# First stage of a hybrid layer kernel: tile products split into halves, the short filter in another PSUM bank, the layer norm moved ahead

## The chip, the cores and the metric

One core of one Trainium2 chip runs the whole program in one launch. The metric is the device time in microseconds; the time of the kernel before is the median of three runs. One more execution was taken with a profile, and all rows below come from it.

## The reference, cut to what matters

The input is 8 sequences of 512 tokens with 128 features. The layer is a delta-rule mixer (4 heads of 32), a linear layer, a softmax attention with 16 heads, and the linear layer again, each behind a layer norm and with a residual. Only the first stage of the mixer is touched. What it computes, per sequence:

```
x = layernorm(hidden)
q, k, v = silu(causal_conv4(x @ Wq)), silu(causal_conv4(x @ Wk)), silu(causal_conv4(x @ Wv))
beta = sigmoid(x @ Wb)
q, k = l2norm(q), l2norm(k)                 # per head, later per chunk of 32 tokens:
A = tril((k*beta) @ k.T, -1);  T = inv(I + A)
u = T @ (v*beta);  w = T @ (k*beta);  attn = tril(q @ k.T)
fir_short = causal_dwconv3(v);  fir_long = causal_dwconv63(v)
```

The recurrence over the chunks, the long filter, the gate and everything else come in later stages.

## The kernel before

The first stage is `delta_phase`. It works on pairs of sequences (1024 tokens, 8 tiles of 128), 4 pairs in all, and runs a software pipeline of 6 turns, written out by `turns()`: in turn f the engines do the front of pair f (projections, k·k products, attention products, filters), the elimination that inverts the triangular matrices of pair m = f-1, and the last products u and w of pair l = f-2. Nothing is planned at run time: each engine has one hand-written order, and semaphores (`Signal`) tie them.

TensorE's order in a turn is: `turn` (transposes of the normalised x into T_PS), `project` 0 (q), `u_product(l)`, `project` 1 (k), `w_product(l)`, `project` 2 (v), `products` (k·k), `gates`, `sums`, `beta_by_heads`, `v_turn`, `attend` (k·q), `short_fir`, `reverse`. A projection with its causal convolution is 8 accumulating matmuls in the code (two sequences, four taps), which the trace shows as 16 matmuls of 128x512. The tile products (`by_heads`: u, w, k·k and k·q) are 128 calls of 32x32 with one line number, L486; the trace shows them as 256 matmuls and 256 weight loads.

PSUM holds four double banks: T_PS, PJ[0], PJ[1] and MID. MID takes the tile products. T_PS takes in turn the transposed x, the gates and the sums of squares, the transposed v, the short filter and the reversed v. So `v_turn`, `short_fir`, `reverse` and the next `turn` follow each other through one bank, each waiting for ScalarE's copy of the one before (`v_out`, `f_out`, `r_out`).

VectorE's order in a turn is: `eliminate(m)` (62 small dependent operations, L324 and L326), `turn_products(f)` (it transposes the k·k products, L330), `turn_inverse(m)`, `scale_rows(m)`, `start_inverse`, `masked(f)` (L363), `by_heads_rows(f)`, `factors(f)`, `moments(f+1)` (L300 to L305), `norm(f+1)` (L309 and L312), `q_norms(f)`, `value_factors(f)`. ScalarE does the copies, the silu and sigmoid functions and three square roots; its square root for the norm of the next pair (`norm`, L194) stands last in the turn, and `k_root`, which `value_factors` waits for, stands just ahead of it. In turn 4 there is no front: `eliminate(3)` runs, then `u_product(3)` and `w_product(3)`, and the next stage (`scan_phase`) begins when the block has ended.

Ahead of the stage `load_all` loads the weights in a block of its own; the x of the first two pairs is loaded inside the stage. TensorE waits, ahead of its first `turn`, for all weights made by VectorE (`weights`, L383 and L386).

Of the kernel before, what the change touches and what calls it, by code (L numbers as in the profile page):

```python
# [61 lines left out]
def delta_phase(nc, d, keep, S_in):  # L62
# [3 lines left out]
    with ExitStack() as ctx:  # L66
# [91 lines left out]
        def _(sp):  # L158
            def load(p):
                if p >= 2:  # L160
                    sp.wait_ge(xT_ps.sem, xT_ps.at(p - 2))
                sp.dma_start(x_in[p % 2], d["x"][:, tiles(p), :]).then_inc(x_loaded[p % 2].sem, 16)
# [10 lines left out]
            load(0)  # L173
            load(1)
# [14 lines left out]
        def _(act):  # L189
# [53 lines left out]
            def v_out(p):  # L243
                act.wait_ge(vt_ps.sem, vt_ps.at(p))
                nc.scalar.activation(v_tok[:, tiles(p), :], T_PS[:].rearrange("p a (b c) -> p (a b) c", c=H), ACT.Copy).then_inc(vt_out.sem, 1)

            def f_out(p):
                act.wait_ge(fs_ps.sem, fs_ps.at(p))
                nc.scalar.activation(fs_tok[:, tiles(p), :], T_PS[:].rearrange("p a (b c) -> p (a b) c", c=H), ACT.Copy).then_inc(fs_out.sem, 1)

            def r_out(p):
                act.wait_ge(rev_ps.sem, rev_ps.at(p))
                nc.scalar.activation(vrev[:, tiles(p), :], T_PS[:].rearrange("p a (b c) -> p (a b) c", c=H), ACT.Copy).then_inc(rev_out.sem, 1)
# [10 lines left out]
            for f, m, l in turns():  # L264
# [21 lines left out]
        @block.vector  # L286
        def _(dve):
# [9 lines left out]
            def moments(p):  # L297
                dve.wait_ge(x_loaded[p % 2].sem, x_loaded[p % 2].at(p // 2))
# [111 lines left out]
        def _(pe):  # L410
# [16 lines left out]
            def project(p, i):  # L427
                if i == 0:
                    pe.wait_ge(xT_ready.sem, xT_ready.at(p))
                    if p:  # L430
                        pe.wait_ge(silu_ready.sem, silu_ready.at(p - 1))
                elif i == 2:
                    pe.wait_ge(silu_ready.sem, silu_ready.at(p, 1))
                for s in range(PAIR):
                    for j in range(CONV):
                        last = nc.tensor.matmul(PJ[i % 2][:, s], wt[:, i, j], xT[:, s, j:j + L], start=j == 0, stop=j == CONV - 1)  # L436
                last.then_inc(proj_ps.sem, 1)
# [21 lines left out]
            def v_turn(p):  # L459
                pe.wait_ge(silu_ready.sem, silu_ready.at(p, 3))  # L460
                pe.wait_ge(root_ready.sem, root_ready.at(p))
                pe.wait_ge(beta_out.sem, beta_out.at(p))
                for t in range(PT):
                    x0 = FS - 1 + P * (t % TS)
                    last = nc.tensor.transpose(T_PS[:, t // TS, P * (t % TS):P * (t % TS) + P], vpad[:, t // TS, x0:x0 + P], ident[:])
                last.then_inc(vt_ps.sem, 1)

            def short_fir(p):
                pe.wait_ge(vt_out.sem, vt_out.at(p))
                for t in range(PT):  # L470
                    for j in range(FS):
                        x0 = j + P * (t % TS)
                        last = nc.tensor.matmul(T_PS[:, t // TS, P * (t % TS):P * (t % TS) + P], vpad[:, t // TS, x0:x0 + P], fsd[:, j], start=j == 0, stop=j == FS - 1)
                last.then_inc(fs_ps.sem, 1)

            def reverse(p):
                pe.wait_ge(fs_out.sem, fs_out.at(p))
                for s in range(PAIR):
                    last = nc.tensor.matmul(T_PS[:, s], keep["anti"][:, HP:HP + P], v_tok[:, PT * p + TS * s:PT * p + TS * s + TS, :], start=True, stop=True)
                last.then_inc(rev_ps.sem, 1)  # L480

            def by_heads(left, right):
# [1252 lines left out]
```

## Time and profile before

| | us |
|---|---|
| median of 3 runs | 1838.16 (1822.5 to 1850.45) |
| profiled execution, its own time | 1836.06 |
| span of its trace | 1834.0 |
| TensorE matmuls busy in the span | 1412.8 (77%) |
| VectorE busy in the span | 1160.5 (63%) |
| mean granted TensorE clock | 0.84 |

The time lies 2.1 us above the span of the trace. The engines' shares are averages over stages with different limits. The first stage ends at 319.8 us in the trace; the rest of the span belongs to stages that the diff leaves alone. A granted clock of 1.00 is 2.4 GHz, one of 0.50 is 1.2 GHz. Matmuls are pipelined and their ends are modelled, so groups that follow each other overlap by about 0.1 us in the rows.

### The profile page before, as it was taken

The numbers are of one execution on the slowest core, as the hardware profiler recorded it, in microseconds if no ns is written. First come the engines' busy times: TensorE is split into PE (matmuls) and PEld (weight loads), VectorE is DVE, ScalarE is ACT, GpSimd is POOL, SyncE is SP. The second block draws the span as 40 slices with busy tenths as digits, with TensorE's granted clock in tenths as the row PEclk, the third lists the DMA queues.
The fourth block names the chain that finished last, engine by engine and source line by source line (L and its number), as shares of the span: only waits on it lengthen the run. The fifth ranks groups of instructions, "written<-read, shape, count | busy, mean of one in ns | idle before, by whom it ended". The sixth has DMA issues, their size and how long they took to land. (4 is left out here: it accounts for less than half of the span.)

```text
span 1834.0 us, 46152 instructions
## 1 busy us (share of the span) xinstructions
PE 1412.8 (77%) x17288; PEld 913.8 (50%) x17288; DVE 1160.5 (63%) x2988; ACT 745.8 (41%) x1832; POOL 453.0 (25%) x539
## 2 busy tenths in 40 slices
PE   5778783874344545579989999989899899999994
PEld 3554562773133233135555555555555555555564
DVE  1565735222767656357777778768767777777765
ACT  1222220111422313145655555555555555555552
POOL 0000000110231231413433341333234133323402
PEclk8788785566656556579999999999999999999997
DMA  1000000232000000000000000000000000000001
GB/s 45 23 11 3 13 3 15 59 84 74 0 1 1 0 0 0 0 1 1 2 3 2 1 3 1 2 3 1 3 2 2 3 2 1 3 2 1 2 2 46
DMA packets 30680, 19.37 MB, mean 11 GB/s; under 512 B 18624, under 2 KB 28768, under 8 KB 30304
## 3 DMA queue, kind: packets, MB, share of 16 engines
q1 hardware_dynamic: 26304, 13.99, 3.0%
q8 instruction: 152, 2.49, 0.6%
q10 hardware_dynamic: 4128, 2.10, 0.4%
q14 instruction: 96, 0.79, 0.1%
HBM read 12.15 MB, written 2.10 MB: 8 GB/s over the span
## 5 line engine op out<-in xcount | busy, mean ns | idle before, releaser
L1359 ACT ACTIVATE Pm<-aps,nmx 128x128 f32<-128x128 f32 (+3 forms) x512 | 269.4, 526 | 127.7 <-DVE nmx L1439 126.7
L1275 POOL TENSOR_TENSOR fl_tok<-fl_tok,rb 128x512 f32<-128x512 f32 x128 | 162.8, 1272 | 615.6 <-DVE rb L1386 615.6
L1439 DVE TENSOR_REDUCE nmx<-aps 128x1 f32<-128x128 f32 (+3 forms) x512 | 246.7, 482 | 56.0 <-PE aps L1525 55.7
L1533 PE MATMUL aps<-ident,Pm 128*128 128x128 f32 x1280 | 242.5, 288 | 0.0
L1501 PE MATMUL aps<-wqkvT,azT 128*128 128x512 f32 x384 | 218.8, 654 | 23.1 <-DVE rb L1386 16.6
L1546 PE MATMUL aps<-PTs,fs_tok 128*64 128x128 f32 x2560 | 196.1, 283 | 8.5 <-ACT PTs L1334 8.1
L1546 PEld LDWEIGHTS aps<-PTs,fs_tok 128*64 128x64 f32 x2560 | 137.3, 137 | 111.4 <-issue 67.0
L1410 DVE COPY PTs<-aps 128x128 f32<-128x128 f32 (+2 forms) x384 | 159.6, 416 | 14.0 <-PE aps L1533 13.6
L1533 PEld LDWEIGHTS aps<-ident,Pm 128*128 128x128 f32 x1280 | 139.4, 142 | 44.7 <-issue 41.6
L1381 DVE TENSOR_TENSOR fl_tok<-aps,rope 128x512 f32<-128x512 f32 x128 | 87.6, 685 | 93.5 <-ACT sqb L1313 93.5
L1313 ACT ACTIVATE sqb<-aps 128x512 f32<-128x512 f32 x128 | 76.3, 596 | 145.3 <-PE aps L1501 144.2
L1291 POOL TENSOR_TENSOR fl_tok<-fl_tok,inv 128x512 f32<-128x512 f32 x128 | 128.9, 1045 | 1.3
L1496 PE MATMUL aps<-ident,fl_tok 128*128 128x128 f32 x512 | 85.9, 292 | 33.5 <-DVE kTl L1392 21.1
L1519 PE MATMUL aps<-kTh,qTh 64*128 64x128 f16 (+3 forms) x512 | 80.4, 310 | 36.7 <-issue 16.4
L1359 ACT ACTIVATION_READ_ACCUMULATOR Pm<-aps,nmx 128x1 f32 x512 | 102.6, 200 | 0.0
L436 PE MATMUL pj<-xT,wt 128*128 128x512 f32 x192 | 96.8, 666 | 4.5 <-ACT xT L198 4.5
L1501 PEld LDWEIGHTS aps<-wqkvT,azT 128*128 128x128 f32 x384 | 64.3, 210 | 44.4 <-DVE rb L1386 29.2
L1496 PEld LDWEIGHTS aps<-ident,fl_tok 128*128 128x128 f32 x512 | 57.5, 145 | 57.7 <-DVE kTl L1392 22.7
L1397 DVE TENSOR_REDUCE ss<-sqb 128x8 f32<-128x512 f32 x128 | 86.0, 672 | 0.0
L1519 PEld LDWEIGHTS aps<-kTh,qTh 64*128 64x128 f16 x512 | 24.7, 93 | 119.3 <-ACT Pm L1359 69.8
L1507 PE MATMUL aps<-ident,rs 128*64 128x128 f32 x1024 | 70.0, 279 | 13.8 <-DVE kTl L1392 6.7
L1334 ACT ACTIVATE PTs<-aps 128x512 f32<-128x512 f32 x128 | 76.2, 595 | 6.2 <-PE aps L1533 5.4
(235 smaller groups left out, 2430.7 us busy)
## 6 DMA issues: line engine op xcount, KB each, us to landing
band<-in_fir_z SPq DMA_DIRECT2D x8, 512.0 KB, 4.4
out_x<-v_tok ACTq DMA_DIRECT2D x2, 1024.0 KB, 5.1
wqkvT<-in_wqkvT SPq DMA_DIRECT2D x1, 1536.0 KB, 6.7
v_tok<-in_x SPq DMA_DIRECT2D x2, 512.0 KB, 4.0
fs_tok<-in_x SPq DMA_DIRECT2D x2, 512.0 KB, 4.9
x_all<-vrev SPq DMA_DIRECT2D x4, 256.0 KB, 3.2
x_all<-vrev SPq DMA_DIRECT2D x4, 192.0 KB, 3.6
woT<-in_woT SPq DMA_DIRECT2D x1, 512.0 KB, 7.5
```

The lines of the kernel that those rows point to most:

```text
L436: last = nc.tensor.matmul(PJ[i % 2][:, s], wt[:, i, j], xT[:, s, j:j + L], start=j == 0, stop=j == CONV - 1)
L1275: nc.gpsimd.tensor_tensor(ra[:, n], ra[:, n], rb[:, n % 2], ALU.add).then_inc(add_done.sem, 1)
L1291: nc.gpsimd.tensor_tensor(a3, a3, inv[:, n].unsqueeze(2).broadcast_to([P, HH, DH]), ALU.mult).then_inc(rope_done.sem, 1)
L1359: nc.scalar.activation(Pm[:, u % 4, 0:w], bank(u)[:, 0:w], ACT.Exp, bias=nmx[:, u % 4:u % 4 + 1], accum_out=rs[:, g % 2, a, i:i + 1]).then ...
L1381: nc.vector.tensor_tensor(ra[:, n].rearrange("p (h c) -> p h c", c=DH), Q_BANK[:].rearrange("p (h c) -> p h c", c=DH), tab[:, 0:1].broadca ...
L1410: nc.vector.tensor_copy(PT_[:, u % 4, 0:w], PT_BANK[u % 2][:, 0:w]).then_inc(pt_done[0].sem, 1)
L1439: nc.vector.tensor_reduce(nmx[:, u % 4:u % 4 + 1], bank(u)[:, 0:w], AX.X, ALU.max, negate=True).then_inc(max_done.sem, 1)
L1496: last = nc.tensor.transpose(Q_BANK[:, a * P:(a + 1) * P], ra[:, n, a * P:(a + 1) * P], ident[:])
L1501: nc.tensor.matmul(Q_BANK[:], zT[:, t * P:(t + 1) * P], K["wqkvT"][:, c0:c0 + W], start=True, stop=True).then_inc(proj.sem, 1)
L1519: nc.tensor.matmul(dst[:, 0:w], qTh[q, half, n, ts], kTh[q, half, n, 0:w], start=True, stop=False)
L1533: last = nc.tensor.transpose(PT_BANK[u % 2][:, j * P:(j + 1) * P], Pm[:, u % 4, j * P:(j + 1) * P], ident[:])
L1546: last = nc.tensor.matmul(O_BANK[g % 2][DH * a:DH * a + DH, i * P:(i + 1) * P], V[:, g // T4 % 2, j, c0:c0 + DH], PT_[:, (u + a) % 4, j * ...
```

## The change

The tile products are issued in two halves of 64 calls (one sequence each), and u and w halves stand between halves of the q and k projections. `gates` moves between the two halves of the v projection, `sums` behind it, and the k·k products move behind `sums`, with `v_turn` between their halves. `v_turn`, `reverse` and `short_fir` now share PJ[1] instead of T_PS, in the order v_turn, reverse, short_fir, so the next `turn` waits only for `root_ready` and `beta_out`. `moments(f+1)` moves ahead of `turn_products(f)`, and `norm(f+1)` ahead of `masked(f)`; ScalarE's order changes to match. The x of the first two pairs is loaded ahead of the weights, in the first block, and wqkv lies in the free end of x_all. The number of arithmetic operations is the same.

```diff
@@ scalar
                 if f is not None:
+                    sigmoid(f)
                     silu_v(f)
-                    sigmoid(f)
                     beta_copy(f)
+                    v_out(f)
                     q_root(f)
-                    v_out(f)
-                    f_out(f)
+                    if f + 1 < PAIRS:
+                        norm(f + 1)
                     r_out(f)
                     k_root(f)
-                    if f + 1 < PAIRS:
-                        norm(f + 1)
+                    f_out(f)
@@ vector
                 if f is not None:
+                    if f + 1 < PAIRS:
+                        moments(f + 1)
                     turn_products(f)
...
-                    masked(f)
                     by_heads_rows(f)
                     factors(f)
                     if f + 1 < PAIRS:
-                        moments(f + 1)
                         norm(f + 1)
+                    masked(f)
                     q_norms(f)
                     value_factors(f)
@@ tensor
             def turn(p):
                 pe.wait_ge(xn_ready.sem, xn_ready.at(p))
                 if p:
-                    pe.wait_ge(rev_out.sem, rev_out.at(p - 1))
+                    pe.wait_ge(root_ready.sem, root_ready.at(p - 1))
+                    pe.wait_ge(beta_out.sem, beta_out.at(p - 1))
...
             def v_turn(p):
                 pe.wait_ge(silu_ready.sem, silu_ready.at(p, 3))
-                pe.wait_ge(root_ready.sem, root_ready.at(p))
-                pe.wait_ge(beta_out.sem, beta_out.at(p))
...
             def short_fir(p):
-                pe.wait_ge(vt_out.sem, vt_out.at(p))
+                pe.wait_ge(rev_out.sem, rev_out.at(p))
...
             def reverse(p):
-                pe.wait_ge(fs_out.sem, fs_out.at(p))
+                pe.wait_ge(vt_out.sem, vt_out.at(p))
...
                 if f is not None:
                     turn(f)
-                    project(f, 0)
+                    project(f, 0, 0)
                 if l is not None:
-                    u_product(l)
+                    u_product(l, 0)
                 if f is not None:
-                    project(f, 1)
+                    project(f, 0, 1)
                 if l is not None:
-                    w_product(l)
+                    u_product(l, 1)
                 if f is not None:
-                    project(f, 2)
-                    products(f)
+                    project(f, 1, 0)
+                if l is not None:
+                    w_product(l, 0)
+                if f is not None:
+                    project(f, 1, 1)
+                if l is not None:
+                    w_product(l, 1)
+                if f is not None:
+                    project(f, 2, 0)
                     gates(f)
+                    project(f, 2, 1)
                     sums(f)
+                    products(f, 0)
+                    v_turn(f)
+                    products(f, 1)
                     beta_by_heads(f)
-                    v_turn(f)
-                    attend(f)
+                    reverse(f)
+                    attend(f, 0)
+                    attend(f, 1)
                     short_fir(f)
-                    reverse(f)
@@ first loads
+                    for dst, src in first:
+                        sp.dma_start(dst, src).then_inc(sem, 16)
                     for n in names:
                         sp.dma_start(keep[n][:], d[n]).then_inc(sem, 16)
...
+                         [(keep[n][:, TILES - PT:, :], d["x"][:, PT * i:PT * i + PT, :]) for i, n in enumerate(("v_tok", "fs_tok"))] + [(keep["wqkv"], d["wqkv"])])
```

## Rows read from the trace of the kernel before

**Rows 1.** Busy time and granted clock (PEclk) by stretch: turns 2 and 3, and the tail.

```profile
137.30:210.00 72.70, 56.35 (x1205) 37.60 (x1205) 38.61 (x106) 15.02 (x18) 0.00 (x0) 0.81 0.03 9
210.00:274.10 64.10, 53.93 (x1208) 36.90 (x1208) 34.01 (x80) 13.79 (x15) 0.00 (x0) 0.82 0.02 5
274.10:319.80 45.70, 14.73 (x1025) 13.32 (x1024) 25.63 (x66) 5.24 (x6) 0.38 (x3) 0.57 0.06 13
```

**Rows 2.** Timeline of the start (start us, us, engine, line, operation, idle before and releaser).

```profile
8.38 0.42 SPq L162 DMA_DIRECT2D v_tok<-in_x  x1
...
12.50 1.64 DVE L300 BATCH_NORM_STATS2 stats<-v_tok 128x6 f32<-128x128 f32 x8 [12.50 <-DMA v_tok<-in_x]
```

**Rows 3.** Timeline of TensorE in turn 2: u products, k projection, w products.

```profile
149.30 1.84 PE L486 MATMUL mid<-fl_tok,vb_ht 32*32 32x32 f32 x194
153.55 0.74 PE L486 MATMUL mid<-fl_tok,vb_ht 32*32 32x32 f32 x62 [2.41 <-issue]
154.21 8.83 PE L436 MATMUL pj<-xT,wt 128*128 128x512 f32 x16
...
166.69 0.87 PE L486 MATMUL mid<-fl_tok 32*32 32x32 f32 x78 [2.01 <-issue]
```

**Rows 4.** Timeline of TensorE at the end of turn 2.

```profile
189.18 1.94 PE L465 MATMUL t_ps<-ident,vpad 128*128 128x128 f32 x8 [1.96 <-ACT root L237]
...
196.17 6.94 PE L473 MATMUL t_ps<-fsd,vpad 128*128 128x128 f32 x48
204.22 1.98 PE L479 MATMUL t_ps<-v_tok,anti 128*128 128x512 f32 x4 [1.11 <-ACT fs_tok L249]
209.95 1.97 PE L424 MATMUL t_ps<-ident,fs_tok 128*128 128x128 f32 x8 [3.74 <-DVE fs_tok L312]
213.03 8.60 PE L436 MATMUL pj<-xT,wt 128*128 128x512 f32 x16 [1.11 <-ACT xT L198]
```

**Rows 5.** Timeline of TensorE in turn 3.

```profile
221.56 2.35 PE L486 MATMUL mid<-fl_tok,vb_ht 32*32 32x32 f32 x256
223.85 7.14 PE L436 MATMUL pj<-xT,wt 128*128 128x512 f32 x16
...
248.86 2.43 PE L442 MATMUL t_ps<-wb,xT 128*128 128x4 f32 x16
251.15 3.55 PE L448 MATMUL t_ps<-blk,d_tok 128*128 128x4 f32 x16
```

**Rows 6.** By stretch as in rows 1, shorter stretches, chosen for the clock.

```profile
72.80:75.80 3.00, 1.98 (x4) 0.68 (x4) 1.31 (x12) 0.93 (x2) 0.00 (x0) 1.00 0.00 0
79.60:86.20 6.60, 5.49 (x13) 3.02 (x14) 5.95 (x22) 2.31 (x2) 0.00 (x0) 0.50 0.37 108
110.40:118.80 8.40, 6.54 (x61) 6.42 (x60) 5.97 (x6) 1.97 (x4) 0.00 (x0) 0.50 0.00 0
154.70:157.90 3.20, 3.20 (x5) 1.35 (x4) 2.92 (x9) 0.65 (x1) 0.00 (x0) 0.50 0.02 5
224.00:230.80 6.80, 6.80 (x16) 2.79 (x16) 6.22 (x18) 0.98 (x1) 0.00 (x0) 1.00 0.01 2
```

**Rows 7.** By stretch: VectorE (the third busy column) from the k·k products on.

```profile
180.90:209.90 29.00, 20.21 (x380) 18.12 (x379) 17.11 (x42) 5.25 (x9) 0.00 (x0) 0.75 0.06 13
249.00:270.60 21.60, 17.88 (x374) 17.31 (x375) 12.65 (x16) 2.99 (x5) 0.00 (x0) 0.68 0.01 3
```

**Rows 8.** Timeline of VectorE in turn 3: `value_factors`, ahead of the elimination.

```profile
275.36 0.19 DVE L359 TENSOR_TENSOR g<-rk_ht,beta_ht 128x32 f32<-128x32 f32 x1 [4.87 <-ACT rk_ht L241]
```

**Rows 9.** Timeline of TensorE in the tail: the u products of pair 3.

```profile
303.25 1.70 PE L486 MATMUL mid<-fl_tok,vb_ht 32*32 32x32 f32 x109 [16.41 <-DVE vb_ht L341]
306.90 1.93 PE L486 MATMUL mid<-fl_tok,vb_ht 32*32 32x32 f32 x128 [1.95 <-issue]
```

**Rows 10.** Timeline of ScalarE at the end of the v projection of turn 0.

```profile
57.04 1.28 ACT L237 ACT_TABLE_LOAD   x1
...
60.70 1.02 ACT L245 ACTIVATE v_tok<-t_ps 128x1024 f32<-128x1024 f32 x1 [2.08 <-PE t_ps L465]
```

More of the change, by code:

```diff
@@ L425, in turn, with project @@
                 last.then_inc(xT_ps.sem, 1)
[L427 to L437, printed above, removed]
+            def project(p, i, s):
+                if s == 0:
+                    if i == 0:
+                        pe.wait_ge(xT_ready.sem, xT_ready.at(p))
+                        if p:
+                            pe.wait_ge(silu_ready.sem, silu_ready.at(p - 1))
+                    elif i == 1 and p:
+                        pe.wait_ge(fs_out.sem, fs_out.at(p - 1))
+                    elif i == 2:
+                        pe.wait_ge(silu_ready.sem, silu_ready.at(p, 1))
+                for j in range(CONV):
+                    last = nc.tensor.matmul(PJ[i % 2][:, s], wt[:, i, j], xT[:, s, j:j + L], start=j == 0, stop=j == CONV - 1)
+                if s == PAIR - 1:
+                    last.then_inc(proj_ps.sem, 1)
             def gates(p):
@@ L472, in short_fir @@
                         x0 = j + P * (t % TS)
-                        last = nc.tensor.matmul(T_PS[:, t // TS, P * (t % TS):P * (t % TS) + P], vpad[:, t // TS, x0:x0 + P], fsd[:, j], start=j == 0, stop=j == FS - 1)
+                        last = nc.tensor.matmul(PJ[1][:, t // TS, P * (t % TS):P * (t % TS) + P], vpad[:, t // TS, x0:x0 + P], fsd[:, j], start=j == 0, stop=j == FS - 1)
                 last.then_inc(fs_ps.sem, 1)
             def reverse(p):
-                pe.wait_ge(fs_out.sem, fs_out.at(p))
+                pe.wait_ge(vt_out.sem, vt_out.at(p))
@@ L478, in reverse, with by_heads @@
                 for s in range(PAIR):
-                    last = nc.tensor.matmul(T_PS[:, s], keep["anti"][:, HP:HP + P], v_tok[:, PT * p + TS * s:PT * p + TS * s + TS, :], start=True, stop=True)
+                    last = nc.tensor.matmul(PJ[1][:, s], keep["anti"][:, HP:HP + P], v_tok[:, PT * p + TS * s:PT * p + TS * s + TS, :], start=True, stop=True)
                 last.then_inc(rev_ps.sem, 1)
-            def by_heads(left, right):
-                for n in range(PC):
+            def by_heads(s, sem, left, right):
+                for n in range(STEPS * s, STEPS * s + STEPS):
@@ L484, in by_heads @@
                     for h in range(NH):
                         q = slice(DK * h, DK * h + DK)
-                        last = nc.tensor.matmul(MID[q, n // STEPS, CH * (n % STEPS):CH * (n % STEPS) + CH], left(q, n), right(q, n), start=True, stop=True)
-                return last
+                        last = nc.tensor.matmul(MID[q, s, CH * (n % STEPS):CH * (n % STEPS) + CH], left(q, n), right(q, n), start=True, stop=True)
+                if s == PAIR - 1:
+                    last.then_inc(sem, 1)
@@ new lines, in attend, with u_product @@
+            def attend(p, s):
+                if s == 0:
+                    pe.wait_ge(A_ready.sem, A_ready.at(p))
+                by_heads(s, attn_ps.sem, lambda q, n: con_k[q, tokens(n)], lambda q, n: wq[q, PC * p + n, 1, :])
+            def u_product(p, s):
+                if s == 0:
+                    pe.wait_ge(TT_ready.sem, TT_ready.at(p))
+                    pe.wait_ge(scaled.sem, scaled.at(p))
+                    if p + 1 < PAIRS:
+                        pe.wait_ge(attn_out.sem, attn_out.at(p + 1))
+                    else:
+                        pe.wait_ge(w_out.sem, w_out.at(p - 1))
+                by_heads(s, u_ps.sem, lambda q, n: vb_ht[q, n, :], lambda q, n: TT[q, n, :])
@@ L517, in _, with w_product @@
+            def w_product(p, s):
+                if s == 0:
+                    pe.wait_ge(u_out.sem, u_out.at(p))
+                by_heads(s, w_ps.sem, lambda q, n: kb_ht[q, n, :], lambda q, n: TT[q, n, :])
             for f, m, l in turns():
@@ L1596, in sb, with load_all @@
             return ctx.enter_context(nc.sbuf_tensor(name, shape, dt))
-        def load_all(names, sem, also=()):
+        def load_all(names, sem, also=(), first=()):
             with nc.Block() as block:
@@ L1606, in _ @@
                         sp.dma_start(dst, src).then_inc(sem, 16)
-                    sp.wait_ge(sem, 16 * (len(names) + len(also)))
+                    sp.wait_ge(sem, 16 * (len(first) + len(names) + len(also)))
         def loaded(names_shapes, stack):
```

50 lines of the change are left out of this document (18 added, 32 removed).

## The prediction

> **What bounds the kernel now.** I read the busy time by stretch first, because the shares of the whole span say nothing about one stage. The stage under the diff ends at 319.8 us of a span of 1834.0; what follows it is unchanged, so the question is how much earlier the stage ends. Its turns 2 and 3 last 72.7 and 64.1 us; TensorE is busy for 56 and 54 us of them, VectorE for 39 and 34 [rows 1]. So inside the turns TensorE's chain sets the pace. Next I read TensorE's timeline for the gaps of that chain. There are three kinds. First, waits through the shared bank: 1.96 us ahead of the transposes of v (ScalarE's table load of 1.28 us for the square root lies in it, rows 10), 1.11 us ahead of the reversal, 3.74 us ahead of the next turn's transposes, for the norm [rows 4]. Second, gaps named "issue" inside the tile products, 1.95 to 2.41 us each [rows 3, 9]; no semaphore ends them. Counted in matmuls they lie at multiples of 128: behind the gap of u in turn 2 come 62 tile matmuls, 16 of the projection and 178 of w, together 256, and then the next gap [rows 3]. With its weight load each matmul is two instructions, so I read them as TensorE waiting for its next block of instructions, which tile products use up faster than it comes. Third, the clock: behind such a gap it is at 0.50 (1.2 GHz) for over 3 us [rows 6] (from 154.70), and the projection takes 8.83 us; behind the 256 tile matmuls of turn 3 that ran without a gap it stays at 1.00 (2.4 GHz) and the projection takes 7.14 us [rows 5, 6]. The tail is different: from the k·k products of turn 3 the end hangs on VectorE, which stands idle 4.87 us for ScalarE's k root behind the reversal [rows 8], eliminates, and only then frees u and w [rows 9].
>
> **The start.** The x of pair 0 was issued at 8.38 and its moments began at 12.50 [rows 2]. Now it is issued first in the block of the weights. That block ended just ahead of 8.38; two more issues on SP's queue, some 0.5 us each, and 1 MB ahead of the small loads push its end to about 9.5 (an estimate; 9.0 if the transfers hide, 11 if the small loads queue behind them). The chain behind the moments, up to TensorE's first transposes, is the same. Gain 3.0 us, from 1.5 to 3.5. That wqkv lies elsewhere costs nothing: same load, same readers.
>
> **Waits, turns 0, 1 and 2.** The norm wait of 3.74 us goes if the norm is ready. VectorE's work from the k·k products to the end of the norm is 17.11 us in turn 2 [rows 7], of which the moments (1.64 for their first part in rows 2, some 2.5 in all) now come earlier, in its idle time, and masking (one operation on 128x1024, 1.2) comes later: 13.4 us, with gaps about 14. TensorE needs from the same point some 0.6 for beta's narrow matmuls, 1.4 of wait (below), 2.0 for the reversal, 2.4 to 5 for attend, and 4.6 to 7 for the filter: 11 to 16, nearest to the high end by the rows of turn 2 (6.94 for the filter, rows 4; attend has a gap). So the wait is 0, at worst 3 us a turn. The 1.11 us wait between filter and reversal goes: the filter now waits for the reversal's copy, and attend covers it. The 1.96 us ahead of v's transposes goes, since they need only silu, and that copy lies under the sums (3.55 us, rows 5). In its place the reversal waits for v_out, which on ScalarE is queued behind the beta copy: some 0.2 and 1.02 [rows 10], and two handoffs of 0.1 make 1.4 us. Behind that wait on TensorE stand attend, the filter and the next turn; the square root's table load comes behind v_out and is covered by the reversal. Sum: 3.74 + 1.11 + 1.96 - 1.4 = 5.4 us a turn, three times. A table load for silu behind the sigmoid is added each turn; it lies under the second half of the v projection (3.4 us or more), and costs 1.3 a turn if that cover is gone.
>
> **Issue gaps.** A half is 128 matmuls, and behind each half of u and w stand 8 projection matmuls, 3.6 us at full clock. I take the gaps of u and w as gone: 2.41 + 2.01 in turn 2, 2.1 in turn 3 (u had none there). The k·k products lose theirs too: six gaps of this kind, 2.0 to 2.4 us each, are counted in turns 1 to 3, of u once, of w twice and of k·k three times (rows 3 show the first two). Attend stays whole and keeps its gap. The bounds are from none of it to all of these. The Trainium skill ("Runtime: NRT & Kernel Launch", "Instruction fetch mechanics") says instructions are refilled in blocks of 256 and that crossing one is mostly hidden. The block size agrees with the spacing of the gaps in rows 3; the hiding does not, with 2 us at a crossing. By that rule the split would gain nothing for the gaps, and the time would be that of rival (a). Each added group costs: 194 matmuls take 1.84 us and 256 take 2.35 [rows 3, 5], so 8.2 ns each on 0.25 us; 1 more group in turns 0 and 1, 3 more in turns 2 and 3, 2.0 us in all.
>
> **The clock.** Without the gaps behind u and w, the k and v projections of turn 2 and the v projection of turn 3 save 8.83 - 7.14 = 1.7 us each. Against that, gates now stand inside the v projection; the narrow matmuls of gates and sums run at 0.50 [rows 6] (from 110.40), so I charge a cold second half, 1.7 us in each of four turns (0 to 1.7). At the turns' start the q projection takes 8.60 us behind 3.7 us of idle [rows 4] and would take 7.14 if the clock is held. It is now preceded by the filter, 2.0 us of transposes and 1.1 us of wait; a wait of 1.1 us with the short reversal behind it left the clock at 1.00 [rows 6] (from 72.80). I take 1.5 us, three times (0 to 2 each). The Trainium skill ("TensorE: Matmul & The Clock Gate", "Part 4: PE-mode transpose") says that transposes do not count as busy for the clock. The row at 79.60 [rows 6], where the clock stays at 0.50 through the transposes and into the projection, does not speak against it, but they start cold there; by that rule the 1.5 would be 0, which is rival (f).
>
> **Turn by turn.** Turn 0: 5.4 + 1.5 - 1.7 - 0.25 = 5.0 us gained. Turn 1: 2.0 more for the k·k gap, 7.0. Turn 2: 5.4 + 1.5 + 6.4 (three gaps) + 3.4 - 1.7 - 0.75 = 14.2. With the start, turn 3 begins 29.2 us earlier. In turn 3 the k·k products end later relative to the turn: gates 2.43, sums 3.55 and v's transposes 1.94 now stand ahead of them [rows 4, 5], 7.9 us, and 0.75 and 1.7 for groups and cold half; against 4.2 for two gaps and 1.7 for the clock. Net 4.5 us later.
>
> **The tail.** Before, 275.36 - 248.9 = 26.5 us lie between the end of the k·k products (where gates begin, rows 5) and the start of the elimination [rows 8]. Now masking waits for nothing late (attend ends 7 to 11 us after k·k), and k_root stands ahead of the filter's copy; VectorE's own work is 12.65 us there [rows 7], with gaps and the 0.19 operation 13.3. Gain 13.2 us. From there on, 275.36 to the stage's end at 319.8 [rows 1, 8], nothing changes. What is late next is this VectorE work itself.
>
> Sum: 29.2 - 4.5 + 13.2 = 37.9 us. The profiled execution took 1836.06 with its span of 1834.0, so 1798. Its time lies 2.1 under the median of the runs shown, 1838.16; I give 1798. The runs before lie from 1822.5 to 1850.45, so about 2% (37 us) is what a measurement tells from no change.
>
> **The rivals.** (a) The gaps stay. The block count is the same, and the gap at 306.90 [rows 9] came 109 matmuls after TensorE had waited 16.4 us, so a rest ahead does not always help. Then the six counted gaps (12.6 us) and the clock behind them (5.1) are kept: 1798 + 17.7 = 1816. For the forecast speaks that u in turn 3 ran 256 without one [rows 5]. (b) The clock falls also between the halves. The q terms go (4.5), the terms behind u and w too (5.1), and one cold stretch more in turns 2 and 3 (3.4): 1811. For it: the clock falls at any 2 us gap; against it: row 224.00 [rows 6]. (c) Slower: the mixture of tile halves and projections holds the clock at 0.50 throughout. One projection matmul takes 7.14 / 16 = 0.446 us at full clock [rows 5], so the 192 of the stage take 86 us, some 97 with the cold starts counted above, and 171 if all are cold (an estimate: twice 86). That is 74 us more, against the 35 that are gained outside the clock terms: 1836 + 74 - 35 = 1875. It turns slower once about half of that time is cold; row 224.00 speaks against it. (d) Better: the clock holds over gates too (6.8) and over sums (an estimate of 1 us a turn, from 3.55 against 2.43 for as many matmuls, rows 5): 1787. (e) The change does not do what it says, since the norm or the copies stay on the chain: 11.2 us of norm wait (3.74 a turn) and the 3.0 of the start come back: 1812. (f) The clock holds between the halves but falls at each turn's start, since the filter is followed by 3.1 us of transposes and wait: 1798 + 4.5 = 1803. The rule on transposes quoted above from the Trainium skill bears on it.
>
> **How the numbers follow.** Forecast 1798, chance 0.50, own range 1790 to 1808 from the bounds above and the scatter of the median; (a) 0.14; (b) 0.10; (c) 0.03; (d) 0.10; (e) 0.06; (f) 0.07. The range of 8 in 10 runs from 1784 to 1817. Faster by over 2% means under 1801: (d), and four fifths of the forecast's chance, 0.50; slower by over 2%: (c), 0.03; the rest, 0.47, lies within 2%.
>
> **What would show it.** In the profile after: moments begin near 9.5; no wait of over 0.5 us ahead of L424's transposes; a wait of 1.4 us ahead of the reversal; no issue gap among u and w halves in turns 2 and 3, and q and k projection halves at 3.6 us with clock 1.00; the k·k products of turn 3 end near 224, the elimination of pair 3 begins 13 us later, and the next stage's first matmul is near 282. The prediction is wrong if gaps or cold stretches between the halves are as many as before, if the norm is what the transposes wait for, or if a later stage takes longer than its 1514 us.

## The result, and the profile after

| | before | changed |
|---|---|---|
| median of the runs, us | 1832.43 (1822.5 to 1850.45, 4 runs) | 1770.43 (1766.19 to 1787.42, 4 runs) |
| profiled execution, us | 1836.06 | 1766.19 |
| its span, us | 1834.0 | 1764.0 |
| end of the first stage in it, us | 319.8 | 260.2 |

The ratio is 0.9697, with an interval from 0.9601 to 0.9792. The kernel is faster by 55 us by this ratio (0.0303 times 1832), where 38 were forecast; the median of 1770 lies under the range of 1784 to 1817. Every ratio in this document leaves out the runs more than 1.5% above the fastest of their kernel; the medians are of all runs, and the profiled executions of b_beta_norm_ahead and b_attend_split below are two of those left out.

First by stretch, as in [rows 1]: turns 0, 1, 2 and 3 of the changed kernel (each up to the next transposes, turn 3 up to the u products of pair 2), and the tail. The columns are busy us and count of PE, PEld, DVE, ACT, POOL, then the granted clock.

```profile
19.40:68.20 48.80, 43.49 (x692) 28.39 (x693) 17.22 (x55) 13.12 (x16) 0.00 (x0) 0.90 0.09 22
68.20:113.90 45.70, 41.23 (x695) 26.18 (x694) 33.14 (x88) 14.15 (x17) 0.00 (x0) 0.96 0.09 24
113.90:166.20 52.30, 46.64 (x1205) 30.44 (x1206) 39.58 (x107) 16.20 (x19) 0.00 (x0) 0.97 0.05 12
166.20:217.70 51.50, 46.45 (x1210) 30.48 (x1208) 35.46 (x88) 15.98 (x18) 0.00 (x0) 0.97 0.05 12
217.70:260.20 42.50, 14.72 (x1029) 13.27 (x1030) 24.17 (x59) 5.12 (x5) 0.44 (x3) 0.62 0.01 3
```

Turns 2 and 3 last 52.3 and 51.5 us instead of 72.7 and 64.1, and the clock in them is 0.97 where it was 0.81 and 0.82. TensorE's busy time itself fell by 10 and 7 us though it does the same work: the same matmuls ran at a higher clock.

TensorE's timeline of turn 1, from its transposes to the next ones, answers to [rows 4] and [rows 5]:

```profile
68.24 1.04 PE L424 MATMUL t_ps<-ident,fs_tok 128*128 128x128 f32 x8
70.43 17.44 PE L438 MATMUL pj<-xT,wt 128*128 128x512 f32 x40 [1.16 <-ACT xT L195]
87.71 1.84 PE L445 MATMUL t_ps<-wb,xT 128*128 128x4 f32 x16
89.41 3.68 PE L438 MATMUL pj<-xT,wt 128*128 128x512 f32 x8
92.93 1.84 PE L451 MATMUL t_ps<-blk,d_tok 128*128 128x4 f32 x16
94.70 1.29 PE L487 MATMUL mid<-d_tok 32*32 32x32 f32 x128
95.92 1.09 PE L466 MATMUL pj<-ident,vpad 128*128 128x128 f32 x8
96.94 0.62 PE L487 MATMUL mid<-d_tok 32*32 32x32 f32 x48
98.77 0.88 PE L487 MATMUL mid<-d_tok 32*32 32x32 f32 x80 [1.21 <-issue]
99.58 0.44 PE L459 MATMUL t_ps<-beta,ident 128*32 128x8 f32 x32
101.26 3.51 PE L480 MATMUL pj<-v_tok,anti 128*128 128x512 f32 x4 [1.24 <-ACT v_tok L242]
...
113.87 1.09 PE L424 MATMUL t_ps<-ident,v_tok 128*128 128x128 f32 x8
```

There is no wait ahead of L424: the 3.74 us are gone. Gates take 1.84 us, sums 1.84 instead of 3.55, v's transposes 1.09 instead of 1.94, x's transposes 1.04 instead of 1.97. The second half of the v projection, 3.68 us behind the gates, is warm. Only the reversal, behind its wait of 1.24 us, is slower than before (3.51 against 1.98 us), and not always: when the same kernel was profiled again, it took 1.98 us in this turn and 3.44 in turn 0. The turn's norm on VectorE ended at 113.8, just as the transposes began: that bound is near.

In turn 2 the halves of u, each behind half a projection, have no gap and leave the clock alone (compare [rows 3]):

```profile
120.93 3.70 PE L438 MATMUL pj<-xT,wt 128*128 128x512 f32 x8
124.56 1.29 PE L487 MATMUL mid<-fl_tok,vb_ht 32*32 32x32 f32 x128
125.78 3.70 PE L438 MATMUL pj<-xT,wt 128*128 128x512 f32 x8
```

The start, against [rows 2]: the moments began at 10.39 instead of 12.50, ended by the end of the loads' block.

```profile
10.39 1.65 DVE L298 BATCH_NORM_STATS2 stats<-v_tok 128x6 f32<-128x128 f32 x8 [10.39 <-PEq L1617]
```

Beyond the stage the profiled pair differs by 10.4 us more (1834.0 - 319.8 against 1764.0 - 260.2), in stages that the diff leaves alone. The next part shows what those are.

### The profile page after: what moved, and what is told of

Its sections match the earlier page's. It is cut to its first block and busy times, and to the rows that moved or that the text cites. A ratio compares the mean times of both kernels' runs of the same rounds, so it can differ in the third digit from the quotient of the medians.

```text
span 1764.0 us, 46151 instructions
## 1 busy us (share of the span) xinstructions
PE 1380.0 (78%) x17288; PEld 892.5 (51%) x17288; DVE 1160.5 (66%) x2988; ACT 750.4 (43%) x1836; POOL 452.5 (26%) x539
## 5 line engine op out<-in xcount | busy, mean ns | idle before, releaser
L1427 DVE COPY PTs<-aps 128x128 f32<-128x128 f32 (+2 forms) x384 | 159.8, 416 | 14.0 <-PE aps L1550 13.6
L438 PE MATMUL pj<-xT,wt 128*128 128x512 f32 x192 | 88.7, 612 | 4.5 <-ACT xT L195 4.5
L1513 PEld LDWEIGHTS aps<-ident,fl_tok 128*128 128x128 f32 x512 | 57.4, 145 | 57.7 <-DVE kTl L1409 22.7
```

What stands on the lines that cost most here:

```text
L1427: nc.vector.tensor_copy(PT_[:, u % 4, 0:w], PT_BANK[u % 2][:, 0:w]).then_inc(pt_done[0].sem, 1)
L1513: last = nc.tensor.transpose(Q_BANK[:, a * P:(a + 1) * P], ra[:, n, a * P:(a + 1) * P], ident[:])
```

## The experiments

Two measures stand beside each time: the end of the first stage (the first matmul of the scan, `ws<-wq,S`), and the length of the gate stage, from its first to its last transpose (`gps<-ident,hT`). All are from the one profiled execution of each kernel.

| kernel | stage ends | gate stage | span | median, us (runs) | ratio to the kernel before |
|---|---|---|---|---|---|
| before | 319.8 | 260.1 | 1834.0 | 1832.43 (4) | |
| changed | 260.2 | 249.4 | 1764.0 | 1770.43 (4) | 0.9697 (0.9601 to 0.9792) |
| before_again | 315.8 | 248.9 | 1825.0 | 1827.06 (1) | |
| after_again | 264.7 | 261.7 | 1781.6 | 1783.73 (1) | |
| e_halves_only | 305.6 | 274.0 | 1837.5 | 1834.64 (4) | 0.9965 (0.9891 to 1.0039) |
| e_old_order | 292.3 | 262.0 | 1814.9 | 1809.35 (4) | 0.9839 (0.9753 to 0.9924) |
| e_whole_uw | 269.9 | 260.0 | 1788.5 | 1789.09 (4) | 0.9711 (0.9634 to 0.9788) |
| e_gates_with_sums | 261.1 | 249.6 | 1765.9 | 1771.44 (4) | 0.9639 (0.9561 to 0.9717) |
| e_shift48 | 316.6 | 274.2 | 1846.1 | 1848.29 (1) | |
| b_beta_ahead | 263.6 | 261.8 | 1783.0 | 1770.23 (6) | 0.9647 (0.9535 to 0.9758) |
| b_beta_norm_ahead | 261.0 | 274.5 | 1794.8 | 1778.33 (4) | 0.9676 (0.9542 to 0.981) |
| b_split_only | 261.7 | 248.9 | 1767.8 | 1773.3 (6) | 0.9655 (0.9583 to 0.9726) |
| b_norm_split | 257.3 | 262.1 | 1777.3 | 1779.6 (6) | 0.966 (0.9603 to 0.9717) |
| b_attend_split | 251.3 | 274.3 | 1783.0 | 1768.8 (5) | 0.9581 (0.9415 to 0.9747) |

Each ratio is taken against runs of the kernel before that were taken along with it. The medians of those lay between 1829 and 1854 us, so medians of different rows of the table compare only roughly.

**What repeats.** The two kernels, unchanged, were profiled once more.

> The kernel before, unchanged, profiled once more, to see what of its time repeats. If the first stage is set by its own waits, it ends at 319.8 again within 5 us. If the stages behind it scatter by themselves (the gate stage took 249 to 274 us in the profiles so far, with the same instructions), the first TensorE transpose of the gate stage to the last is 249 to 275 us here, and not tied to the first stage.

> The changed kernel, unchanged, profiled once more. Theory: the first stage ends at 260 within 5 us, and what the profiled pair showed beyond it (10.4 us in the stages behind) is scatter of the gate stage, so here it may be anything from 249 to 275 us. Rival: the change shortens the gate stage too, and it takes 249 to 251 us again.

The stage ended at 315.8 and 264.7, within 5 us of the first profiles, so the change is worth 51 to 60 us there, 55 by the means (317.8 and 262.5), which agrees with the ratio's 55. The 4 us between the two profiles of the kernel before are mostly the clock again. In before_again the k projection behind the gap in u of turn 2, and the v projection behind the gap in w of turn 3, stayed at full clock:

```profile
151.86 0.74 PE L486 MATMUL mid<-fl_tok,vb_ht 32*32 32x32 f32 x62 [2.11 <-issue]
152.53 7.14 PE L436 MATMUL pj<-xT,wt 128*128 128x512 f32 x16
...
233.81 0.25 PE L486 MATMUL mid<-fl_tok 32*32 32x32 f32 x5 [2.14 <-issue]
234.00 7.14 PE L436 MATMUL pj<-xT,wt 128*128 128x512 f32 x16
```

In the first profile they took 8.83 and 8.84 us. So a gap of 2 us is often followed by the low clock, but not always (rival (b) had "at any 2 us gap"), and a stage's end read from one profile can be off by some 5 us.

The rival (a shorter gate stage by the change) fell: the changed kernel's gate stage took 261.7 us this time, and that of the kernel before 248.9. Over all fourteen profiles it takes one of three lengths, about 249, 261 or 274 us, with the same instructions, and everything behind it takes 1108 to 1111. (The scan between the first stage's end and the gate stage takes 144 to 150.) One of its rows of `w1s` matmuls shows what differs (x16 is the count, then the shortest, the median and the longest in ns): the kernel before, profiled first; then profiled again; then e_halves_only:

```profile
L1059 PE MATMUL gps<-sT,w1s x16: 587/1056/1217, 498.5 to 645.4; 32*128 32x512 f32 x16
```

```profile
L1059 PE MATMUL gps<-sT,w1s x16: 587/587/692, 498.6 to 637.8; 32*128 32x512 f32 x16
```

```profile
L1076 PE MATMUL gps<-sT,w1s x16: 1056/1056/1217, 487.9 to 648.3; 32*128 32x512 f32 x16
```

The 16 come in two bursts, 8 in each, among 24 matmuls of 512 columns. A burst takes 12 us at full clock and 23 at the low one. In the kernel before the first burst (from 498.5) ran at 0.97 and the second (from 627.2) at 0.50; in before_again both ran at 1.00, and in e_halves_only both at 0.50. So the three lengths are no burst cold, one, or both. All fourteen profiles fit: the four of 274 us have a shortest `w1s` matmul of 1052 ns or more, the six of 261 a shortest of 587 and a longest of 1214 or more, and the four of 249 a median of 587. Of the 70 us between the two profiled spans, 10.7 (260.1 against 249.4) are one such burst, not the change. What decides the clock that a burst meets was not tried. The gate stages of the profiles lie up to 25 us apart by it, and the runs of one kernel spread over 17 to 38 us; that the unprofiled runs spread for the same reason is likely, not shown.

**Do narrow matmuls lower the clock, or the gap ahead of them?**

```diff
-                    gates(f)
                     project(f, 2, 1)
+                    gates(f)
                     sums(f)
```

(and silu of v ahead of the sigmoid on ScalarE, as in the kernel before).

> The changed kernel with gates moved from between the two halves of the v projection to behind it, so that gates and sums (32 narrow matmuls, 3.6 us at full clock) stand together; silu of v is put ahead of the sigmoid again. Theory G (the clock before fell because of the issue gaps and waits around the narrow matmuls, not because of them): gates and sums stay at 1.84 us each, clock 1.00, stage end within 2 us of the 260.2 of the changed kernel, time about 1766 to 1772. Theory N (narrow matmuls lower the clock by themselves, and the change escaped it by spreading them): sums and what follows run at clock 0.50, 4 to 5 us a turn, stage end near 278, time near 1786.

The stage ended at 261.1. Five stretches of turn 0 (gates; sums; first half of k·k; v's transposes; second half of k·k), with the clock behind the POOL column:

```profile
45.00:46.60 1.60, 1.60 (x17) 1.60 (x15) 0.00 (x0) 1.38 (x2) 0.00 (x0) 1.00 0.00 0
46.80:48.50 1.70, 1.70 (x17) 1.70 (x16) 0.00 (x0) 0.92 (x2) 0.00 (x0) 1.00 0.00 0
48.60:49.70 1.10, 1.10 (x129) 1.10 (x128) 0.00 (x0) 0.00 (x0) 0.00 (x0) 1.00 0.00 0
49.80:51.40 1.60, 1.60 (x12) 1.35 (x8) 0.00 (x0) 0.00 (x0) 0.00 (x0) 0.57 0.04 10
51.50:53.60 2.10, 1.96 (x129) 1.83 (x128) 0.00 (x0) 0.00 (x0) 0.00 (x0) 0.54 0.00 0
```

Theory G holds for the narrow matmuls themselves: 32 of them in a row behind a dense projection run at 1.00. But N is not wholly wrong: behind them the clock falls, and v's transposes and half of the k·k products run near 0.5 (the transposes take 1.77 us instead of 1.10). It falls without any gap: TensorE stands still nowhere in these rows. The same comes in turns 1 to 3. So here a run of small matmuls was followed by the low clock without a gap. In this kernel that costs nearly nothing, since the issue gap that the second half of the k·k products had (1.01 us in the changed kernel) is then missing in turns 0, 1 and 3; that the slower products no longer outrun their supply is the likely reason. Spreading gates and sums is not where the time came from.

**TensorE's old order, everything else as changed.**

```diff
                     project(f, 2, 0)
+                    project(f, 2, 1)
+                    products(f, 0)
+                    products(f, 1)
                     gates(f)
-                    project(f, 2, 1)
                     sums(f)
-                    products(f, 0)
+                    beta_by_heads(f)
                     v_turn(f)
-                    products(f, 1)
-                    beta_by_heads(f)
```

(and u and w whole, between whole projections; silu of v ahead of the sigmoid).

> The changed kernel's bank, norm order, VectorE order and early x, but TensorE's old order: u, w and the k-k products whole and behind whole projections, then gates, sums, beta, v's transposes, reversal, attend, filter. Theory G: the gap inside the k-k products comes back each turn, and with it cold gates, sums and transposes (1.84 to 2.4 or 3.5 us, 1.84 to 3.55, 1.1 to 1.94): stage end 285 to 292, time near 1797, which is the forecast's 1798 by another way. Rival (waits through the bank and the norm are what mattered): stage end under 275.

The stage ended at 292.3, at the edge of what theory G said; the rival (under 275) fell. The median was 1809, not 1797, with a gate stage of 262.0 us in its profile. Turn 1, k·k products to reversal:

```profile
97.63 2.02 PE L487 MATMUL mid<-d_tok 32*32 32x32 f32 x216
101.74 0.54 PE L487 MATMUL mid<-d_tok 32*32 32x32 f32 x40 [2.09 <-issue]
102.21 3.29 PE L445 MATMUL t_ps<-wb,xT 128*128 128x4 f32 x16
105.36 3.55 PE L451 MATMUL t_ps<-blk,d_tok 128*128 128x4 f32 x16
...
109.39 1.97 PE L466 MATMUL pj<-ident,vpad 128*128 128x128 f32 x8
112.47 3.78 PE L480 MATMUL pj<-v_tok,anti 128*128 128x512 f32 x4 [1.11 <-ACT v_tok L242]
```

With the k·k products ahead of them again, a gap of 2.09 us stands in front of gates and sums, and they, the transposes and the reversal all run at the low clock (3.29, 3.55, 1.97 and 3.78 us against 1.84, 1.84, 1.09 and 3.51 in the changed kernel). Bank, norm, the reversal ahead of attend and early x are worth 317.8 - 292.3 = 25.5 us. The run does not tell what brings the low clock: the old order puts two things at once ahead of gates and sums, the gap and a run of 256 tile products in place of half a projection. Turn 0, where the k·k products have no gap, speaks for the gap: 14 of the 16 gates matmuls took 1.73 us, at full clock, and the sums, behind a gap of 0.72 us, 3.05. The cold stretch without a gap above speaks for the run. The transposes of x took 1.04 us here as well, in turns 1 to 3: their gain comes with the wait of 3.74 us that went, not with the order.

**u and w whole, everything else as changed.**

```diff
                     project(f, 0, 0)
-                if l is not None:
-                    u_product(l, 0)
-                if f is not None:
                     project(f, 0, 1)
                 if l is not None:
+                    u_product(l, 0)
                     u_product(l, 1)
```

(w likewise.)

> The changed kernel with u and w issued whole again (256 matmuls without a projection between their halves), all else as changed. Theory G: in turns 2 and 3 up to four issue gaps of 2 us come back, and behind each the clock falls for 3.4 us (1.7 us each): stage end 270 to 275, time near 1780. Rival (the spacing of the tile products does not matter, the rest of the change did it): stage end within 2 us of 260.2.

The stage ended at 269.9. Three gaps came back (2.28 and 2.16 us in turn 2, 2.10 in turn 3, none in u of turn 3, as before), so the halves are worth some 5 to 10 us (269.9 against 264.7 and 260.2), and the order of k·k, gates, sums and v's transposes 292.3 - 269.9 = 22.4 us, within some 5 us. The cold stretches behind the gaps were fewer than expected: k's projection behind u ran at 7.14 us. But a wait of 0.62 us for the norm stood ahead of turn 3's transposes, and behind it the q projection took 8.83 us.

**The halves alone, on the kernel before.** The same edit of u and w on the old kernel.

> The kernel before with only one thing changed: halves of u and w between halves of the q and k projections. Theory G: four gaps of turns 2 and 3 and the cold stretches behind them go: stage end 13 us earlier than 319.8, near 307, time near 1822. If the clock also holds on through v's projection to gates, up to 18 us. Rival: the halves take over their gaps (the block count is the same): no change.

The stage ended at 305.6: 10 to 14 us earlier than in the two profiles of the kernel before, as said. The v projection of turn 2 took 7.14 us instead of 8.83 [rows 3 show the k projection]. The time says "no change" (ratio 0.9965, 0.9891 to 1.0039): this profile had a gate stage of 274.0 us, 14 more than the first of the kernel before, and a gain of 10 us cannot be seen in four runs if each may carry 0, 12 or 25 us of that. Only the stage's end in the trace shows it.

**Are the gaps instruction blocks?**

```diff
             last.then_inc(taps_ps.sem, 1)
+            for j in range(24):
+                nc.tensor.matmul(MID[:, 0, 0:H], ident[:], ident[:], start=True, stop=True)
             pe.wait_ge(cleared.sem, 3)
```

> The kernel before with 24 matmuls more (48 in the trace), ahead of TensorE's first transposes, into a bank that is overwritten later. If the issue gaps are waits for the next block of instructions, every gap comes 48 matmuls earlier in its group: attend of turn 0 from 197 to about 149, k-k of turn 1 from 216 to 168, u, w and k-k of turn 2 from 194, 178 and 161 to 146, 130 and 113. If they belong to the data or to the semaphores, they stay where they are. The number of gaps, and the time, within 10 us of the kernel before.

The k·k products of turn 1, in the kernel before and in this one:

```profile
105.22 2.02 PE L486 MATMUL mid<-d_tok 32*32 32x32 f32 x216
109.29 0.55 PE L486 MATMUL mid<-d_tok 32*32 32x32 f32 x40 [2.05 <-issue]
```

```profile
104.76 1.62 PE L488 MATMUL mid<-d_tok 32*32 32x32 f32 x168
108.56 0.95 PE L488 MATMUL mid<-d_tok 32*32 32x32 f32 x88 [2.18 <-issue]
```

216 became 168. In turn 3, w went from 251 to 203, k·k from 235 to 187, attend from 162 to 114, and the u products behind turn 3 from 238 to 190: each 48 earlier. So the places belong to the count of instructions, 128 matmuls apart, and not to data or semaphores. The count runs on through projections too: from the gap in w of turn 3 back over 16 projection matmuls, 256 matmuls earlier, one lands in u's 219th matmul here, and in the kernel before in the k projection, behind u. Which of the places costs something is another matter, and there the expectation missed: in turn 2 u and w had no gap (one of 1.04 us stood in the v projection), k·k had it one block later (241 = 113 + 128), and u of turn 3, which had none before, had one of 2.44 us, at its 219th matmul. So u of turn 3 ran 256 matmuls without a gap in the kernel before because the place that cost time here fell behind it (the one 128 matmuls earlier, in u as well, cost nothing in either kernel).

**The wait ahead of the reversal.** Three edits towards a faster version. The first moves `beta_by_heads(f)` from behind `products(f, 1)` to behind `products(f, 0)`.

> The changed kernel with beta's narrow matmuls moved from behind the second half of the k-k products to behind the first, ahead of v's transposes. The beta copy is then done when v_out is due, v_out runs beside the second half of the k-k products, and the wait of 1.24 us ahead of the reversal goes; with it the clock is held and the reversal takes 1.98 instead of 3.5 us in turns 1 to 3. But norm(f+1) on VectorE ended at 113.8 in turn 1, when TensorE's transposes began at 113.87, so the norm becomes the wait: 1.2 to 2 us a turn gained in turns 0 and 2, none in turn 1. Stage end 256 to 259. If the norm were no bound: 3 us a turn, stage end near 251.

The wait of 1.24 us went, and the stage ended at 263.6, between the two profiles of the changed kernel: no gain. Turn 1 shows gaps in attend:

```profile
104.46 1.28 PE L487 MATMUL mid<-wq,d_tok 32*32 32x32 f32 x128 [0.44 <-issue]
108.20 1.81 PE L487 MATMUL mid<-wq,d_tok 32*32 32x32 f32 x116 [2.46 <-issue]
```

Attend, which had no gap in turn 1 of the changed kernel, now has two (2.9 us). They may be the wait come back, if TensorE only reached the next blocks sooner, but the two profiles of the changed kernel do not bear this out: the first had 0.87 us of gaps in attend and filter together, and the second 2.98 (1.41 in attend, 1.57 in the filter). Where the gain went is open. The norm, which was expected to be the bound, was not waited for.

**The norm ahead as well.**

```diff
@@ vector
                         moments(f + 1)
+                        norm(f + 1)
...
                     factors(f)
-                    if f + 1 < PAIRS:
-                        norm(f + 1)
@@ scalar
+                    if f + 1 < PAIRS:
+                        norm(f + 1)
                     sigmoid(f)
...
                     q_root(f)
-                    if f + 1 < PAIRS:
-                        norm(f + 1)
```

> The same, and the whole norm of the next pair (moments, square root, scaling) moved ahead of the k-k products on VectorE and ahead of the sigmoid on ScalarE, into VectorE's idle 10 us. Then nothing but TensorE sets the turns: 3 us a turn gained, stage end near 251, time some 9 us under the changed kernel. Rival: ScalarE stands behind the elimination for the square root (one more table load of 1.3 us ahead of the sigmoid), silu of v comes late and v's transposes wait for it: stage end 255 or later.

The stage ended at 261.0, against the 251 expected. The norm was no bound yet, and the gaps stayed (2.46 us in attend of turn 1).

**Attend in halves.**

```diff
                     attend(f, 0)
+                    short_fir(f, 0)
                     attend(f, 1)
-                    short_fir(f)
+                    short_fir(f, 1)
```

> The same again, and attend in halves with half of the short filter between and behind them. Theory G: the last gap of about 2 us in each turn and the cold start of the filter behind it go, 2 to 3 us a turn more: stage end 240 to 244. If VectorE's chain (some 42 us a turn with the norm in it) becomes the bound, turn 1 stays at 44 us or more and the stage ends near 247.

With all three edits the stage ended at 251.3, 9.7 us earlier than without the split; the 240 to 244 of theory G were not reached. In turn 3 the stage's own front is done early, and u waits 1.94 us for the masked products.

Next, the split alone on the changed kernel.

> The changed kernel with one thing more: attend in halves, with half of the short filter between and behind them. The earlier kernel with this and two more edits ended the stage at 251.3, against 261.0 without the split; both other edits moved the end by less than 4 us. So the stage ends near 251, 9 us earlier than in the changed kernel, time near 1762. If the early beta and norm were needed for it (norm at 14 us behind the k-k products, the transposes now due at 13), it ends at 254 to 257.

The split alone gave nothing (261.7). The reason is in the rows ahead of the transposes of turns 2 and 3:

```profile
113.96 1.09 PE L424 MATMUL t_ps<-ident,v_tok 128*128 128x128 f32 x8 [0.47 <-DVE v_tok L310]
...
165.43 1.09 PE L424 MATMUL t_ps<-ident,fs_tok 128*128 128x128 f32 x8 [2.44 <-DVE fs_tok L310]
167.63 5.40 PE L438 MATMUL pj<-xT,wt 128*128 128x512 f32 x8 [1.11 <-ACT xT L195]
```

Here the norm is the wait, and behind it the clock falls and half a q projection takes 5.40 us instead of 3.70. So the edit that was worth nothing by itself (norm ahead) is needed for the one that is worth something. The last run has both, and beta where the changed kernel has it.

> The changed kernel with the norm of the next pair ahead of the k-k products (as in the kernel that had it with the early beta) and attend in halves with halves of the filter, but beta's matmuls where the changed kernel has them. Theory: the split alone gained nothing (261.7), since the transposes then waited 2.44 us for the norm; with the norm ahead it counts, and the early beta is worth nothing, since the wait of 1.24 us that it removes only comes back as an issue gap. So the stage ends at 250 to 253, as with all three edits (251.3), median near 1765. Rival: the early beta matters too, and the stage ends at 254 to 257.

The stage ended at 257.3: the expectation (250 to 253) missed, and its rival was nearer. With the split and the early norm in place, the early beta counts for 6 us in this one pair of profiles: four waits of 1.24 us, and the reversals of turns 2 and 3, which take 3.78 us here. What the rival of b_beta_norm_ahead said shows here as well: with the norm's root ahead of it on ScalarE, silu of v comes late in turn 1, and v's transposes wait 1.14 us for it. The version with all three edits ends its first stage 9 to 13 us earlier than the changed kernel. The other four lie within 8 us of both profiles of the changed kernel, which themselves differ by 4.5, and the intervals in the table do not separate the times of any of them.

## Why the prediction missed

The terms for waits, for the gaps of u and w and for the tail were right, and the term for the clock was not. Point by point, the forecast's steps against the profiled pair, in us gained:

| step | forecast | measured | from |
|---|---|---|---|
| start | 3.0 | 2.1 | transposes at 19.40, not 21.50 |
| turn 0 | 5.0 | 9.2 | 58.0 to 48.8 |
| turn 1 | 7.0 | 12.2 | 57.8 to 45.6 |
| turn 2 | 14.2 | 20.4 | 72.7 to 52.3 |
| turn 3 to the end of k·k | -4.5 | 2.3 | 38.9 to 36.6 |
| tail | 13.2 | 13.6 | 71.0 to 57.4 |
| sum | 37.9 | 59.7 | |

The forecast books the 1.5 us of the next turn's q projection to the turn ahead of it, so by the cuts of this table its turns 0 to 3 would read 3.5, 7.0, 14.2 and -3.0; the sum is the same.

- **The step that failed is "The clock".** It charged 1.7 us in each of four turns for a cold second half of the v projection, and it left gates, sums and both kinds of transposes at their durations of before. The rows at the low clock were read as a property of the narrow matmuls. It was what stood in front of them: e_gates_with_sums ran 32 in a row at or near full clock behind a projection, and e_old_order brought the low clock back by putting the k·k products, with their gap, ahead of them. Whether the gap or the run of tile products does it stays open. The transposes of x got faster because the wait ahead of them went. Over the four turns, v's half never cold (3.68 us each time) makes 6.8 us and the sums make 6.8, more than half of the 21.8 us missed. In turn 1, v's half gives 1.7, sums 1.7, gates 1.4 (3.21 to 1.84), the two kinds of transposes 0.85 and 0.93, and the colder reversal takes back 1.5: about 5 us, and 5.2 were missed. That it comes out so closely is luck: attend took 1.0 us less than before, a gap of 1.21 us stayed in the k·k products, neither was forecast, and the two nearly cancel. The forecast had this as rival (d), with 1 us a turn for sums and nothing for gates and transposes, which gave 1787; the measured sizes give 1776 for the stage alone (1836.06 - 59.7).
- **Waits.** Right: the norm wait and the filter's wait went, and 1.24 us came in place of 1.96 (1.4 forecast). The margin of the norm was as computed: 14.1 us from the k·k products to its end (99.69 to 113.8 in turn 1, forecast about 14).
- **Issue gaps.** Right for u and w. For k·k too much: a gap of 0.84 to 1.21 us stayed in its second half in all four turns, where 0 were forecast. The forecast took u of turn 3 as a sign that a run without a gap is possible; e_shift48 shows that 48 matmuls ahead are enough to bring the gap there. The halves help all the same: with half a projection ahead of each, no place in u and w of turns 2 and 3 cost time in either profile of the changed kernel.
- **The q projections.** Warm, as forecast: 3.70 us a half behind 1.04 us of transposes and 1.16 of wait. The Trainium skill ("TensorE: Matmul & The Clock Gate", "Part 4: PE-mode transpose") says that transposes do not count as busy for the clock. Rival (f), which went by it, did not come, but these rows are no test of it: counted as idle, transposes and wait make 2.2 us, and gaps of 2.11 and 2.14 us with nothing in them left the clock up as well (before_again, above).
- **The start.** 2.1 instead of 3.0: the block with 1 MB more ended at 10.4, within the bounds of 9.0 to 11.
- **The tail.** Right within 0.4 us.
- **Gaps as instruction blocks.** e_shift48 shows that the places go by the count of instructions, as the forecast read from the spacing. The Trainium skill ("Runtime: NRT & Kernel Launch", "Instruction fetch mechanics") says that crossing a block is mostly hidden; here it is mostly hidden among projection matmuls and costs up to 2.6 us among tile products.
- **What lay outside every step:** the gate stage's three lengths. They put 10.7 us into the profiled pair, and up to 25 between two profiles. The forecast's range had the scatter of the median in it, but took the profiled execution, whose gate stage was of the middle length, as its base.

What stays open: what decides the clock that the gate stage's bursts meet; whether a gap or a long run of small matmuls brings the low clock; and why, of the places 128 matmuls apart, some cost 2 us and others nothing (in turns 2 and 3 of the kernel before, no two neighbouring places both cost time in u, w and k·k, and in the tail, where tile products stand back to back, six of eight places did).

## What to carry to other kernels

A duration read at the low clock is no property of the instruction: look at what stood in front of it, and if the change removes that, cost everything behind it at both levels. Long runs of tiny matmuls had gaps of about 2 us here at places set by the count of instructions; put dense matmuls between halves of such a run, and do not book a wait removed close to it as a gain before it is measured. Profile the unchanged kernel twice: here two profiles differed by 4 to 5 us in one stage. When the runs of one kernel spread more than the gain looked for, measure the changed stage's end in the trace beside the time.

## What the runs showed of the hardware

- The granted clock stays at 1.00 through 32 matmuls of 128x4 behind a dense projection, in turns 0, 1 and 3 of e_gates_with_sums, and at 0.92 in the second 16 of turn 2 (16 of them in 1.84 us, against 3.55 at 0.50), and falls behind them, without a gap (0.57 in the transposes that follow the first half of k·k).
- Eight transposes of 128x128 take 1.04 us at 1.00 and 1.94 to 1.97 at 0.50; they, with 1.16 us of wait behind them, did not let the clock fall between the filter and the q projection. With 0.62 us of wait ahead of them as well, in turn 3 of e_whole_uw, the q projection took 8.83 us.
- Tile products of the first stage pause at places 128 matmuls apart, set by the count of instructions ahead, and not at each of them; in back-to-back runs a pause ends some 3.5 us after the one before (303.25 and 306.90 in [rows 9], then the row below).

```profile
310.37 0.53 PE L486 MATMUL mid<-fl_tok,vb_ht 32*32 32x32 f32 x19 [1.54 <-issue]
```

- After an issue gap of 2.0 to 2.4 us the clock was mostly at 0.50 for some us (the k projection in 8.83 us behind 2.41), and sometimes not (7.14 behind 2.11, before_again).
- A burst of 24 matmuls of 512 columns in the gate stage ran at 0.50 throughout, 23 us, in some executions, and at full clock, 12 us, in others of the same kernel; two such bursts give the stage its lengths of 249, 261 and 274 us.
